# First attention: weighings in pairs, sums of four heads collected at once; second attention: results packed by a DMA before their projection

### Which function is being tuned?

```python
# layer 0
scores = jnp.einsum('bhqd,bhkd->bhqk', q, k) * scale
attn = jax.nn.softmax(scores, axis=-1)
out = jnp.einsum('bhqk,bhkd->bhqd', attn, v)
out = out.transpose(0, 2, 1, 3).reshape(b, s, H * DH)
out = out @ w_out.T + residual
# layer 1
q = elu(q) + 1.0; k = elu(k) + 1.0
out = jnp.einsum('blhd,blhde->blhe', q, kv_cumsum)
normalizer = jnp.clip(jnp.einsum('blhd,blhd->blh', q, k_cumsum), 1e-06, None)
out = out / normalizer[..., None]
out = out.reshape(b, l, HIDDEN) @ Wo.T
```

### What does the change do?

In `stage_a` one `collect_sums` takes the sums of two units, four heads, into four blocks of 32 rows; the sums have three buffers in place of two. `weigh` is called for two key tiles in a row. The first scores of the next unit move into `shifted`, ahead of the queries and keys of the unit after it; the products in between (values, output tiles) come at most one to a unit, and the output tiles spread over units 3 to 6 of a sequence. The maxima are turned by two matmuls instead of one transpose. In `stage_b` four transfers copy the odd groups of `o` into the unused partitions of the even ones, denominators over, the inverses are loaded in eight transfers instead of four, and the normalisation and the projection work on two dense groups instead of four. VectorE's and ScalarE's orders follow.

```diff
@@ -752,10 +753,11 @@
         neg_max = sb("neg_max", [P, 2, NT, P], F32R)
         RP = 4
         pr = sb("pr", [P, RP, 2, S])
-        total = sb("total", [P, 2, 2, S])
+        RT = 3
+        total = sb("total", [P, RT, 2, S])
         inv = sb("inv", [P, S])
         inv_by_head = sb("inv_by_head", [P, GROUP, S])
-        RA = 14
+        RA = 16
         att = sb("att", [P, RA, S])
 
         pT = st.bank("pT", (P, 2, S))
...
@@ -931,8 +928,10 @@
                 def transpose_maxima(u):
                     pair, done = begin("neg", u)
                     wait_read(pe, "max", u, NT - 1)
-                    nc.tensor.transpose(pair[:, 0, 0:P], row_max[:, u % 2, :, :].rearrange("p h d -> p (h d)"),
-                                        ident[:]).then_inc(done, 1)
+                    for h in range(2):
+                        last = nc.tensor.matmul(pair[64 * h:64 * h + 64, 0, 0:P], row_max[:, u % 2, h, :], ident[:],
+                                                start=True, stop=True)
+                    last.then_inc(done, 1)
 
                 def shifted(u, t):
                     n = NT * u + t
@@ -947,6 +946,8 @@
                             rows = slice(64 * h, 64 * h + 64)
                             nc.tensor.matmul(pT[:, h, :], k[rows, 1, ks], q[rows, 0, :], start=(i == 0), stop=False)
                     if t == 0:
+                        if u + 1 < UNITS:
+                            scores(u + 1, 0)
                         wait_read(pe, "neg", u)
                     for h in range(2):
                         rows = slice(64 * h, 64 * h + 64)
@@ -968,12 +969,16 @@
                     last.then_inc(pv_done, 1)
 
                 def collect_sums(u):
-                    pe.wait_ge(summed, 3 * u + 3)
-                    if u % GROUP == 0 and u >= GROUP:
+
+                    k = u // 2 % PAIRS
+                    pe.wait_ge(summed, 3 * u + 6)
+                    if k == 0 and u >= GROUP:
                         pe.wait_ge(inv_done, 2 * (u // GROUP))
-                    for h in range(2):
-                        last = nc.tensor.matmul(pD[64 * h:64 * h + 64, :], row_of[:, u % GROUP, :], total[:, u % 2, h, :],
-                                                start=(u % GROUP == 0), stop=(u % GROUP == GROUP - 1))
+                    for i in range(2):
+                        for h in range(2):
+                            j = 32 * (2 * i + h)
+                            last = nc.tensor.matmul(pD[j:j + 32, :], row_of[:, k, :], total[:, (u + i) % RT, h, :],
+                                                    start=(k == 0), stop=(k == PAIRS - 1))
                     last.then_inc(den_done, 1)
 
                 def project_out(b, t):
@@ -1012,35 +1017,41 @@
                 for u in (0, 1):
                     queries_and_keys(u)
                 pe.wait_ge(w_lo_done, 5)
-                for i in range(2):
-                    values(0, 0, i)
+                values(0, 0, 0)
+                pe.wait_ge(fills, 3 + PAIRS)
                 for t in range(NT):
                     scores(0, t)
                 transpose_maxima(0)
-                pe.wait_ge(fills, 3 + GROUP)
                 for u in range(UNITS):
-                    for t in range(NT):
-                        if t == NT - 1 and u + 1 < UNITS:
-                            scores(u + 1, t)
-                        shifted(u, t)
-                        if t >= 1:
-                            weigh(u, t - 1)
-                        elif u >= 1:
-                            weigh(u - 1, NT - 1)
-                        if t == 0 and u + 2 < UNITS:
-                            queries_and_keys(u + 2)
-                        if t == 1 and u >= 1:
-                            collect_sums(u - 1)
-                        if t < NT - 1 and u + 1 < UNITS:
-                            scores(u + 1, t)
-                        if out_at(u, t):
-                            project_out(*out_at(u, t))
-                        if values_at(u, t):
-                            values(*values_at(u, t))
+                    shifted(u, 0)
+                    if u + 2 < UNITS:
+                        queries_and_keys(u + 2)
+                    if u + 1 < UNITS:
+                        scores(u + 1, 1)
+                    shifted(u, 1)
+                    if u >= 1:
+                        weigh(u - 1, 2)
+                        weigh(u - 1, 3)
+                        if u % 2 == 0:
+                            collect_sums(u - 2)
+                    shifted(u, 2)
+                    if u + 1 < UNITS:
+                        scores(u + 1, 2)
+                    what = between(u)
+                    if what and what[0] == "out":
+                        project_out(*what[1:])
+                    elif what:
+                        values(*what[1:])
+                    if u + 1 < UNITS:
+                        scores(u + 1, 3)
+                    shifted(u, 3)
+                    weigh(u, 0)
+                    weigh(u, 1)
                     if u + 1 < UNITS:
                         transpose_maxima(u + 1)
-                weigh(UNITS - 1, NT - 1)
-                collect_sums(UNITS - 1)
+                weigh(UNITS - 1, 2)
+                weigh(UNITS - 1, 3)
+                collect_sums(UNITS - 2)
                 project_last(0)
                 spread_last()
                 project_last(1)
...
@@ -1224,20 +1242,20 @@
 
                     n = NT * u + t
                     pool.wait_ge(exp_done, n + 1)
-                    if t == 1 and u >= 2:
-                        pool.wait_ge(den_done, u - 1)
+                    if t == 1 and u >= RT:
+                        pool.wait_ge(den_done, (u - RT) // 2 + 1)
                     if t >= 2:
                         pool.wait_ge(summed, 3 * u + t - 1)
-                    before = pr[:, n % RP - 1, :, :] if t == 1 else total[:, u % 2, :, :]
-                    nc.gpsimd.tensor_tensor(total[:, u % 2, :, :], before, pr[:, n % RP, :, :],
...
@@ -1247,9 +1265,9 @@
                     if u + 1 < UNITS:
                         qk_low(u + 1)
                     add_up(u, 1)
-                    add_up(u, 2)
                     if u + 2 < UNITS:
                         rope(u + 2)
+                    add_up(u, 2)
                 add_up(UNITS - 1, NT - 1)
 
...
@@ -1432,14 +1451,19 @@
                     sp.dma_start(dens[b % 2, :, :], o[16:P:32, b % 2, :, :].rearrange("j g q -> j (g q)")).then_inc(den_out, 16)
                     sp.wait_ge(den_out, 16 * (b + 1))
                     sp.dma_start(den[:], dens[b % 2, :, :].rearrange("j (r e) -> (j r) e", e=64)).then_inc(den_in, 16)
+                    for j in range(4):
+                        sp.dma_start(o[32 * j + 16:32 * j + 32, b % 2, 0:4:2, :],
+                                     o[32 * j:32 * j + 16, b % 2, 1:4:2, :]).then_inc(odd_in, 16)
                     sp.wait_ge(inv_step, 2 * b + 2)
                     sp.dma_start(invs[b % 2, :, :].rearrange("j (r e) -> (j r) e", e=64), den[:]).then_inc(inv_out, 16)
                     sp.wait_ge(inv_out, 16 * (b + 1))
                     if b >= 1:
                         sp.wait_ge(norm_done, NT * b)
                     for j in range(4):
-                        sp.dma_start(inv_rows[32 * j:32 * j + 16, :, :].rearrange("p g q -> p (g q)"),
-                                     invs[b % 2, j:j + 1, :].to_broadcast([16, 4 * S])).then_inc(inv_in, 16)
+                        for i in range(2):
+                            sp.dma_start(inv_rows[32 * j + 16 * i:32 * j + 16 * i + 16, :, :],
+                                         invs[b % 2, j:j + 1, :].rearrange("j (c i q) -> j c i q", i=2, q=S)[:, :, i, :]
+                                         .to_broadcast([16, 2, S])).then_inc(inv_in, 16)
 
                 def invert_half(h):
 
@@ -1449,13 +1473,18 @@
                     sp.dma_start(there.rearrange("(j g q) -> j g q", j=4, g=4), o[16:P:32, (B - 1) % 2, :, ts]).then_inc(den_out, 16)
                     sp.wait_ge(den_out, 16 * (B + h))
                     sp.dma_start(den[:, 0:32], there.rearrange("(p e) -> p e", e=32)).then_inc(den_in, 16)
+                    for j in range(4):
+                        sp.dma_start(o[32 * j + 16:32 * j + 32, (B - 1) % 2, 0:4:2, ts],
+                                     o[32 * j:32 * j + 16, (B - 1) % 2, 1:4:2, ts]).then_inc(odd_in, 16)
                     sp.wait_ge(inv_step, 2 * (B + h))
                     sp.dma_start(back.rearrange("(p e) -> p e", e=32), den[:, 0:32]).then_inc(inv_out, 16)
                     sp.wait_ge(inv_out, 16 * (B + h))
                     sp.wait_ge(norm_done, NT * (B - 1))
                     for j in range(4):
-                        sp.dma_start(inv_rows[32 * j:32 * j + 16, :, ts],
-                                     back.rearrange("(j g q) -> j g q", j=4, g=4)[j:j + 1, :, :].to_broadcast([16, 4, S // 2])).then_inc(inv_in, 16)
+                        for i in range(2):
```

(102 more changed lines are left out.)

### Where does the old version spend its time?

The page is one execution under the profiler, slowest core; times in us unless marked ns, Lnnn a source line. Parts: engine busy times, 40 slices in busy tenths (PEclk is TensorE's granted clock), DMA queues, the critical chain, the costliest instruction groups (busy, mean ns, idle before and its releaser), DMA issues. The chain is left out here.

```text
span 2049.7 us, 35437 instructions
## 1 busy us (share of the span) xinstructions
PE 1891.4 (92%) x12820; PEld 1311.8 (64%) x12820; DVE 1243.8 (61%) x1863; ACT 935.0 (46%) x1613; POOL 1256.3 (61%) x818
## 2 busy tenths in 40 slices
PE   6998899999999999999999987888985999998998
PEld 5887444544545445454544546666764899998998
DVE  5775566666566675656666545776762666656343
ACT  5885334334243443434334324333320557676554
POOL 3553688778687886878878654456454463435433
PEclk8999799999999999999999999999997999999999
DMA  4243232132231322313232123132224532423222
GB/s 140 103 133 120 77 83 54 40 93 78 73 80 34 93 63 67 79 32 94 62 87 59 32 52 111 43 95 68 61 79 135 169 83 42 131 44 82 42 43 42
DMA packets 83521, 158.78 MB, mean 77 GB/s; under 512 B 15036, under 2 KB 65244, under 8 KB 77652
## 3 DMA queue, kind: packets, MB, share of 16 engines
q1 hardware_dynamic: 64512, 119.85, 21.6%
q0 software_dynamic: 14592, 18.40, 5.5%
q10 hardware_dynamic: 4288, 18.81, 2.5%
HBM read 80.32 MB, written 44.71 MB: 61 GB/s over the span
## 5 line engine op out<-in xcount | busy, mean ns | idle before, releaser
L1197 ACT ACTIVATE a_pr<-a_pT 128x1024 f32<-128x1024 f32 x256 | 262.1, 1024 | 425.2 <-PE a_pT L953 425.2
L1232 POOL TENSOR_TENSOR a_total<-a_total,a_pr 128x1024 f32<-128x1024 f32 x128 | 318.8, 2491 | 149.7 <-ACT a_pr L1197 149.4
L1062 DVE TENSOR_REDUCE a_row_max<-a_pG 128x2 f32<-128x1024 f32 x256 | 309.1, 1220 | 145.4 <-PE a_pG L927 145.1
L966 PE MATMUL a_pA<-a_pr,a_v 128*64 128x512 f32 x1024 | 277.0, 619 | 0.1
L2257 DVE TENSOR_TENSOR c_h_lo<-c_h,c_h_hi 128x256 fp32r<-128x256 f32 x288 | 152.2, 534 | 180.3 <-ACT c_h_hi L2212 171.2
L2212 ACT ACTIVATE c_h<-c_pU,c_b_c 128x256 f32<-128x256 f32 x288 | 141.3, 491 | 169.1 <-PE c_pU L105 167.7
L1232 POOL TENSOR_TENSOR a_total<-a_pr 128x1024 f32<-128x1024 f32 x64 | 151.7, 2371 | 52.1 <-ACT a_pr L1197 51.8
L1213 POOL TENSOR_TENSOR a_by_cos<-a_by_cos,a_swapped 128x1024 f32<-128x1024 f32 x64 | 154.5, 2415 | 31.3 <-DMA a_swapped<-a_by_sin 31.3
L1220 POOL TENSOR_TENSOR a_qk_lo<-a_by_cos,a_qk_hi 128x1024 fp32r<-128x1024 f32 x64 | 158.7, 2480 | 2.3 <-ACT a_qk_hi L1166 2.3
L1056 DVE TENSOR_TENSOR a_by_sin<-a_pG,first_sin 128x1024 f32<-128x1024 f32 x64 | 78.4, 1224 | 134.4 <-PE a_pG L105 130.5
L2310 POOL DMA_INDIRECT out_x<-c_y,c_ids x72 | 118.9, 1651 | 40.9 <-DVE c_y L2273 27.5
(11 more groups left out here) (297 smaller groups left out, 4980.0 us busy)
## 6 DMA issues: line engine op xcount, KB each, us to landing
a_swapped<-a_by_sin SPq DMA_DIRECT2D x256, 128.0 KB, 2.3
a_inv_by_head<-mid_inverses SPq DMA_DIRECT2D x30, 512.0 KB, 6.0
c_raw<-in_weights ACTq DMA_DIRECT2D x5, 2048.0 KB, 12.2
c_x_t<-mid_rows SPq DMA_DIRECT2D x36, 272.0 KB, 2.9
mid_latents<-f_c_parts SPq DMA_DIRECT2D x8, 1024.0 KB, 4.3
first_latents<-mid_latents SPq DMA_DIRECT2D x8, 1024.0 KB, 7.5
f_x_t<-in_x SPq DMA_DIRECT2D x8, 512.0 KB, 3.7
mid_part<-f_out SPq DMA_DIRECT2D x16, 256.0 KB, 2.3
```

Of the source, the lines that this page charges most:

```text
L966: last = nc.tensor.matmul(pA[64 * h:64 * h + 64, :], v[:, t, p, h, :], pr[:, n % RP, h, :], start=(t == 0), stop=(t == NT - 1))
L1062: nc.vector.reduce_max(row_max[:, u % 2, :, t], pair[:], AX.X).then_inc(read, 1)
L1197: nc.scalar.activation(pr[:, n % RP, :, :], pT[:], ACT.Exp, scale=SCALE).then_inc(exp_done, 1)
L1232: nc.gpsimd.tensor_tensor(total[:, u % 2, :, :], before, pr[:, n % RP, :, :], ALU.add).then_inc(summed, 1)
```

### How long did it take before?

| what | value |
|---|---|
| median of three runs | 2052.06 us (2045.66 to 2052.25) |
| profiled execution, its span | 2049.7 us |
| TensorE busy in the span | 1891.4 us (92%) |
| TensorE busy, 400 to 1400 us | 945 us of 1000, granted clock 0.99 |
| GpSimd busy, same stretch | 712 us of 1000 |
| first maxima product of `stage_a` to the last (63 units) | 223.5 to 1202.2 us |
| a unit with two output tiles, one with nothing in between | 20.0 us, 12.8 us |
| from two score matmuls of `shifted` to the next two | 0.23 us |
| five GpSimd operations of a unit, means of lines 1213, 1220, 1232 | 2.42, 2.48, 2.37, 2.49, 2.49 us |
| line 1601, projection in `stage_b`, 256 instructions | 68.4 us busy, 23.2 us idle before them |
| line 1441, issue of the four replicating loads of one sequence | 1.71 us |

### What was expected?

The prediction took TensorE to set the pace in the first attention. It summed 31 + 16 + 5 - 12 + 29 - 15 = 54 us saved, giving 1998 us, between 1964 and 2036 us.

### Did it help?

New time over old: 0.9605, so faster.

The changed kernel takes 1969.03 us (median of four, 1963.99 to 1982.14) against 2052.01 us: 83 us less, a ratio of 0.9605 (95% interval 0.9583 to 0.9626). The profiled execution has a span of 1968.7 us, before 2049.7 us.

The account below looks back on a forecast made before the run.

Parts of the forecast that it names:

- TensorE bounds the first attention: First attention: TensorE sets the pace, 20.0 us for a unit with two output tiles, 12.8 plain, against about 12.3 of GpSimd.
- Half of the collections go: First attention, sums: every second collection, 0.96 us until the scores start, disappears; 32 x 0.96, 31 us saved.
- Weighing in pairs: First attention, TensorE: three or four fewer steps between tile forms a unit, 0.25 us times 64, 16 us saved.
- My price for leaving: First attention, TensorE: leaving a weighing costs some 0.06 us more than going on to the collection.
- More even units: First attention: units of more equal length should shorten waits by 5 us.
- the loop that makes the next queries and keys: First attention: next unit's first scores ahead of the queries close a loop through rotation, swap, rope, high copy; 12 us lost.
- Second attention, 29 less 15: Second attention: half of the 3.7 us projection goes, 29 us over 32 tiles; inverse waits, queue and tail give 15 back.
- The way to slower: First attention: all 110.7 us the high copy waits for the rope come to stand on TensorE, about 2097 us; slower 0.07.

### Why the time fell by 83 us, and where the prediction's sum was off

The main cause: in the first attention TensorE set the pace before and after, and it got 54 us less to do, of 921. (Work here is each of TensorE's steps, from the start of one product to the start of the next, at the length that it has in its quick cases; the rest of the stage is waiting.) Weighing two key tiles in a row saves 30 to 33 us, since the array's tile form, the part of it that one instruction uses, changes less often: splitting the pairs again in the changed kernel raised the work by 30 us, and pairing in the kernel before lowered it by 33. Collecting the sums of four heads at once saves another 22 us. But less work alone was no gain: the kernel before with only the pairs took 2063.2 us, 12 us more than without. It became time because the rest of the new order, one product in every unit and the next unit's first scores ahead of the queries, kept waiting from rising: it fell from 58 to 46 us. With the output tiles two to a unit again the changed kernel took 1994.2 us (25 more), with the first scores behind the queries 1995.7 us (27 more). The second attention adds 16.5 us by the traces; when it alone is put back, the kernel takes 18.9 us more, 15.2 of them in that stage. The single reversals sum to more than 83 us, so they aren't independent shares.

Point by point, the prediction forecast 54 us and 1998 us, in a range of 1964 to 2036 us. The 1969 us measured lie near the lower end of it.

- TensorE bounds the first attention: held. Its busy time fell by 61.7 us, the stage by 65.5.
- Half of the collections go, 31 us: the rows measure 28.5 us. Much less of it is time: with the collection for two heads put back in every unit the kernel took 1982.7 us, 13.7 more, as shorter units wait more for the high copy (13.5 us against 3.3).
- Weighing in pairs, 16 us: the right mechanism with too small a size. I counted three or four changes of form fewer in a unit, and the timeline has 221 fewer in all, about 3.5 a unit. But I charged 0.07 us each, and both experiments give 0.16 to 0.17 us (30 us for 187 changes, 33 for 191). Two lone weighings and their entries take 2.68 us (twice 1.01 and 0.33); a pair with its entry takes 2.19, and 0.23 for the scores that now follow scores, so 0.26 less, and one step less stands behind a change, at 0.34 in place of 0.23. My price for leaving, 0.06, compared a weighing with a collection: a weighing itself takes 0.91 us ahead of its own form and 1.01 ahead of another. The longer step behind the change I left out. The Trainium skill, on its page TensorEngine Tiling (Array Packing), under Key Properties, says that changing the tiling mode, though not the tile, drains TensorE; the trace agrees, with 0.32 us into a weighing against 0.23 from scores to scores.
- More even units bring 5 us, and the loop that makes the next queries and keys (rotation by VectorE, swap by DMA, rope by GpSimd, high copy by ScalarE) costs 12: this is the step that failed. The loop was real, the wait for the high copy grew by 9 us and a reversal took 11 off it. But I took it as the only price of the new place of the scores, against nothing in return. The same place keeps the maxima apart, worth 26 us of waits for them, and one product in every unit is worth 25 us beside the pairs. Where I added 7 us of waiting, 11 went.
- Turning the maxima by two matmuls in place of one transpose stood at nothing in the sum; it costs 5.5 us.
- Second attention, 29 less 15: 27.7 us less projection and 11 us more marked idle time, 16.5 us in the stage. Held.
- The way to slower, all 110.7 us of waiting for the rope landing on TensorE, did not come about: ScalarE's wait fell to 36.1 us. GpSimd's new order, the rope ahead of the third sum, may have done that; no run changed it alone.

So the direction and the range held, and two terms were mis-sized in the same direction: the changes of form by some 15 us, the waits of the new order by 18. The maxima and the collections took 8 us of that back. That the time still fell into the range is owed to the range's width and not to these terms.

### What carries over to other kernels?

Count the places where TensorE's tile form changes, not only its columns: in this kernel each cost about 0.16 us of TensorE's work, and a unit of 15.5 us had about twelve before the change, eight after it. Before trusting such a saving, lay the new order against every wait that its fillers covered, since the same pairs gained nothing in the old order. And when a reordering closes one loop, ask what it spreads out elsewhere; the wait that I could name was the smaller one.

### What did the runs show of the hardware?

- A change of tile form costs TensorE about 0.10 us in the step ahead of it and up to as much in the step behind it. Ahead: 0.32 us instead of 0.23 into a weighing, 1.87 instead of 1.77 out of two. Behind: 0.34 instead of 0.23 for the first scores after a weighing or a collection. The first of two weighings pays about half of that, 0.91 us against 0.86 for the second (1.77 less 0.91). It also comes between 64 and 32 columns: 1.87 us when the weighings are followed by 128x32, 1.77 by 128x64.
- Eight instructions of 512 columns, four side by side, take 1.00 us, four of them, two side by side, 0.96.
- Marked idle time understates short stalls, because modelled ends reach some 0.16 to 0.27 us beyond the next possible start: a step that grew from 0.23 to 0.73 us was marked with 0.23 us of idle.
- SyncE's queue took 0.45 to 0.58 us to issue one of the replicating loads, and 0.63 to 0.90 us for one of the copies from partitions to partitions (3.59 to 4.60 us for eight, 2.52 to 3.61 for four, by sequence).
